# One pass for the last layer's norm, the addition of x and the attention rows of a graph network kernel

**Profile.** One profiled execution on the slowest core, in us unless ns is written; L12 is line 12 of the kernel. 1 busy time (PEld: TensorE's weight loads), 2 busy tenths in 40 slices (PEclk: granted clock), 3 DMA queues, 4 the chain that ended last, 5 costly groups with the idle time before them and its releaser, 6 DMA issues. The chain is left out here.

```text
span 6517.8 us, 60301 instructions
## 1 busy us (share of the span) xinstructions
PE 3532.3 (54%) x11172; PEld 2655.2 (41%) x11173; DVE 2715.0 (42%) x6807; ACT 2015.6 (31%) x4828; POOL 4169.6 (64%) x4384
## 2 busy tenths in 40 slices
PE   5212555556555555555665565555634666666520
PEld 3212444445444444444444454444423444444310
DVE  9893333335433333533333343333355122222226
ACT  6002333334333333433333343333331111111100
POOL 0015777777677777277777637777735777777771
PEclk9555777778777777877777777777766888888755
DMA  1003333333333333233333323333314122222244
GB/s 55 0 26 113 105 105 105 105 105 98 106 105 105 105 105 105 81 105 105 105 105 105 92 91 105 105 105 105 105 56 128 37 42 42 42 42 42 42 109 154
DMA packets 322264, 569.27 MB, mean 87 GB/s; under 512 B 85192, under 2 KB 213616, under 8 KB 322016
## 3 DMA queue, kind: packets, MB, share of 16 engines
q0 software_dynamic: 189632, 431.11, 24.6%
q1 hardware_dynamic: 132512, 136.89, 6.3%
HBM read 487.05 MB, written 80.66 MB: 87 GB/s over the span
## 5 line engine op out<-in xcount | busy, mean ns | idle before, releaser
L977 POOL DMA_INDIRECT region<-gnn_table,gnn_idx x3136 | 2976.3, 949 | 1236.7 <-issue 954.8
L1090 PE MATMUL g_ps<-region,g_hot 128*128 x6656 | 2332.2, 527 | 1623.3 <-SPq L956 1589.3
L1090 PEld LDWEIGHTS g_ps<-region,g_hot 128*128 128x128 f32 x6656 | 1794.7, 276 | 2160.8 <-issue 1778.8
L1157 DVE TENSOR_TENSOR region<-region,g_ps 128x256 f32 x3328 | 1399.5, 421 | 2432.1 <-PE g_ps L1090 1980.1
L988 ACT ACTIVATE g_away<-iota_f,gnn_node 128x128 f32<-128x128 f32 x3328 | 1017.2, 388 | 2469.4 <-PE g_ps L1090 2456.5
L1481 POOL DMA_INDIRECT x_got<-gat_table,gat_idx x1024 | 981.7, 959 | 312.2 <-issue 312.2
L1542 PE MATMUL x_ps<-region 128*128 128x448 f32 x896 | 409.4, 617 | 387.9 <-ACT region L1592 383.0
L994 ACT ACTIVATE g_hot<-g_away 128x1024 f32<-128x1024 f32 x416 | 439.6, 1057 | 13.1
L1542 PEld LDWEIGHTS x_ps<-region 128*128 128x128 f32 x896 | 194.1, 220 | 590.2 <-ACT region L1592 402.7
L1645 DVE TENSOR_TENSOR x_e<-x_got,x_adst 128x128 f32<-128x128 f32 x32 | 9.5, 296 | 957.8 <-DMA x_got<-gat_table,gat_idx 957.8
L1554 PE MATMUL x_ps<-region 128*128 128x256 f32 x1568 | 345.8, 381 | 25.4 <-DVE region L1675 25.4
(11 more groups left out here) (346 smaller groups left out, 2021.0 us busy)
## 6 DMA issues: line engine op xcount, KB each, us to landing
region<-gnn_table,gnn_idx POOLq DMA_INDIRECT x3136, 2.8
gnn_table<-region SPq DMA_DIRECT2D x28, 896.0 KB, 4.4
y<-region SPq DMA_DIRECT2D x28, 896.0 KB, 4.3
region<-y SPq DMA_DIRECT2D x28, 896.0 KB, 11.4
x_got<-gat_table,gat_idx POOLq DMA_INDIRECT x1024, 2.4
res<-x_run SPq DMA_DIRECT2D x32, 384.0 KB, 2.7
region<-in_x SPq DMA_DIRECT2D x7, 896.0 KB, 10.3
a_xg<-in_x SPq DMA_DIRECT2D x7, 896.0 KB
```

The lines of the kernel that those rows point to most:

```text
L977: gp.indirect_dma_start(out=got[:, n % GOT_RING, :], out_offset=None, in_=table, in_offset=bass.IndirectOffsetOnAxis(ap=t.gnn_idx[:, n:n + ...
L1090: last = nc.tensor.matmul(half(4 * k, j), hot[:, k, j, :], got[:, bass.ds(slot[j], 1), :].rearrange("p a b -> p (a b)"), start=True, stop= ...
L1157: ins = v.tensor_tensor(m, m, half(4 * k, j), ALU.add)
```

**Timings so far.**

| what | us |
|---|---|
| median of three executions | 6515.38 |
| the profiled execution | 6519.63 |
| its span in the trace | 6517.8 |
| GpSimd (POOL) busy in the span | 4169.6 |
| VectorE (DVE) busy | 2715.0 |
| ScalarE (ACT) busy | 2015.6 |
| last scatter to the slots starts | 5001.01 |
| first VectorE instruction of the experts' stage | 5011.26 |

**Task.**

```python
for l in range(4):
    ...
    z = relu((h + msg) @ Wl[l] + bl[l] + global_ctx)
    mu = mean(z, axis=-1); var = var(z, axis=-1)
    h = (z - mu) * rsqrt(var + EPS) * gamma[l] + beta[l]
x = x + h                                   # x1
y = layernorm(x)                            # no gamma, no beta
hh = (y @ W_gat).reshape(M, HEADS, NUM_EXPERTS)
a_src = (hh * att_src).sum(-1); a_dst = (hh * att_dst).sum(-1)
...                                         # attention over 131072 edges, experts on y, x + out
```

**Change tried.** The pass at the end of `gnn_layers` is gone. `attention_rows` goes over the groups once, with straight code in place of the loops of ScalarE and TensorE: ScalarE applies the relu, then scales by the inverse deviation with the shift as bias; VectorE multiplies by gamma in one wide instruction; GpSimd adds beta to x, four groups ahead at most; VectorE adds the two (x1) and takes the statistics; ScalarE applies the second norm, TensorE turns it. `t.h` no longer exists, `t.yT` lies where it was, and the matmul with `W_gat` reads `t.yT` in place of a second copy. The experts' buffers `hidden` and `staged` move into the first half of the region. The beginning of the diff's core is the removed pass; the loads on SyncE, which now bring gamma, beta and four groups of x ahead, are left out.

```diff
@@ gnn_layers @@
-            relu(LAYERS - 1, 0)
-            for i in range(NG):
-                if i + 1 < NG:
-                    relu(LAYERS - 1, i + 1)
-                root(LAYERS - 1, i)
...
-            def finish(i):
-                g = (LAYERS - 1) * NG + i
-                zi = z[:, i % 2, :, :]
-                ve.wait_ge(relu_done, SET + g + 1)
-                group_statistics(v, ch, zi, s, var_ready)
-                group_inverse(ve, v, ch, s, std_ready, g)
-                for j in range(GRP):
-                    last = v.scalar_tensor_tensor(zi[:, j, :], zi[:, j, :], s.mv[:, j, 0:1], gam[:, :], ALU.subtract, ALU.mult)
-                ch.link(last)
-                for j in range(GRP):
-                    last = v.scalar_tensor_tensor(t.h[:, i * GRP + j, :], zi[:, j, :], s.rstd[:, j:j + 1], bet[:, :], ALU.mult, ALU.add)
-                last.then_inc(relu_used, 1)
-
...
-            for i in range(NG):
-                finish(i)
-            ve.wait_ge(relu_used, SET + NG)
...
@@ attention_rows @@
         def _(gp):
-            for i in range(NG):
+            def add_beta(i):
+                gp.wait_ge(x_in[i % AHEAD], 16 * (i // AHEAD + 1))
+                xi = xg[:, i % AHEAD, :, :]
+                gp.tensor_tensor(xi, xi, wide(bet), ALU.add).then_inc(x_ready, 1)
+
+            def scatter(i):
                 gp.wait_ge(rows_made, SET + i + 1)
                 for b in range(i * GRP, (i + 1) * GRP):
                     gp.indirect_dma_start(out=slots, out_offset=bass.IndirectOffsetOnAxis(ap=t.start_slot[:, b:b + 1], axis=0),
                                           in_=t.rows[:, b, ROW:TROW], in_offset=None,
                                           bounds_check=COLS * P - 1, oob_is_err=False).then_inc(slots_out, 16)
+
+            gp.wait_ge(affine_in, 32)
+            for i in range(NG):
+                add_beta(i)
+                if i > 3:
+                    scatter(i - 4)
+            for i in range(NG - 4, NG):
+                scatter(i)
             gp.wait_ge(slots_out, 16 * NB)
...
-            def normalise(i):
-                h = t.h[:, group(i), :]
-                ve.wait_ge(x_in, (i + 1) * 16)
-                v.tensor_tensor(h, h, xg[:, :, :], ALU.add).then_inc(x1_ready, 1)
+            def inverse(k, i):
+                group_inverse(ve, v, stat, s[k], std_ready[k], i)
+                v.scalar_tensor_tensor(shift[:, k, :], s[k].mv[:, :, 0], -1.0, s[k].rstd[:, :], ALU.mult, ALU.mult).then_inc(inverse_ready[k], 1)
+
+            def layer_statistics(i):
+                ve.wait_ge(relu_done, SET + i + 1)
+                if i > 0:
+                    ve.wait_ge(scaled, SET + i)
+                group_statistics(v, stat, z[:, i % HELD, :, :], s[0], var_ready[0])
+
+            def add_rows(i):
+                zi, xi = z[:, i % HELD, :, :], xg[:, i % AHEAD, :, :]
+                ve.wait_ge(scaled, SET + i + 1)
+                if i == 0:
+                    ve.wait_ge(affine_in, 32)
+                stat.link(v.tensor_tensor(zi, zi, wide(gam), ALU.mult))
+                ve.wait_ge(x_ready, SET + i + 1)
+                v.tensor_tensor(xi, zi, xi, ALU.add).then_inc(x1_ready, 1)
                 ve.wait_ge(x1_ready, SET + i + 1)
-                group_statistics(v, stat, h, s, var_ready)
-                group_inverse(ve, v, stat, s, std_ready, i)
-                ve.wait_ge(turned, SET + i)
-                for j in range(GRP):
-                    last = v.tensor_scalar(norm[:, j, :], h[:, j, :], s.mv[:, j, 0:1], s.rstd[:, j:j + 1],
-                                           ALU.subtract, ALU.mult)
-                last.then_inc(norm_ready, 1)
+                if i > 0:
+                    ve.wait_ge(norm_ready, SET + i)
+                group_statistics(v, stat, xi, s[1], var_ready[1])
...
-            ve.wait_ge(weights_in, 48)
-            normalise(0)
-            for i in range(NG - 1):
-                normalise(i + 1)
-                rows_of(i)
-            rows_of(NG - 1)
+            for i in range(NG + 3):
+                if i < NG:
+                    layer_statistics(i)
+                if 0 <= i - 1 < NG:
+                    add_rows(i - 1)
+                if i < NG:
+                    inverse(0, i)
+                if 0 <= i - 1 < NG:
+                    inverse(1, i - 1)
+                if i >= 3:
+                    rows_of(i - 3)
 
         @block.scalar
         def _(act):
-            def root(i):
-                act.wait_ge(var_ready, SET + i + 1)
-                nc.scalar.activation(s.std[:, :], s.var[:, :], ACT.Sqrt).then_inc(std_ready, 1)
+            def relu(i):
+                if i >= HELD:
+                    act.wait_ge(turned, SET + i - HELD + 1)
+                for j in range(GRP):
+                    b = i * GRP + j
+                    last = nc.scalar.activation(z[:, i % HELD, j, :], t.msg[:, b, :], ACT.Relu, scale=t.dinv[:, b:b + 1])
+                last.then_inc(relu_done, 1)
+
+            def root(k, i):
+                act.wait_ge(var_ready[k], SET + i + 1)
+                nc.scalar.activation(s[k].std[:, :], s[k].var[:, :], ACT.Sqrt).then_inc(std_ready[k], 1)
+
+            def scale(i):
+                act.wait_ge(inverse_ready[0], SET + i + 1)
+                for j in range(GRP):
+                    zj = z[:, i % HELD, j, :]
+                    last = nc.scalar.activation(zj, zj, ACT.Identity, scale=s[0].rstd[:, j:j + 1], bias=shift[:, 0, j:j + 1])
+                last.then_inc(scaled, 1)
+
+            def normalise(i):
+                act.wait_ge(inverse_ready[1], SET + i + 1)
+                for j in range(GRP):
+                    last = nc.scalar.activation(z[:, i % HELD, j, :], xg[:, i % AHEAD, j, :], ACT.Identity,
+                                                scale=s[1].rstd[:, j:j + 1], bias=shift[:, 1, j:j + 1])
+                last.then_inc(norm_ready, 1)
 
             def turn(i):
                 act.wait_ge(turned, SET + i + 1)
-
-                act.wait_ge(made, SET + i)
-                nc.scalar.activation(normT[:, :, :, :].rearrange("p a b c -> p (a b c)"), both(0), ACT.Copy).then_inc(turned_sb, 1)
                 for k in range(DC):
-                    last = nc.scalar.activation(
-                        t.yT[:, k, bass.ds(i * (GRP * P), GRP * P)].rearrange("p (a b) -> p a b", b=P),
-                        both(0).rearrange("p (a b c) -> p a b c", b=DC, c=P)[:, :, k, :], ACT.Copy)
+                    last = nc.scalar.activation(t.yT[:, k, i * (GRP * P):(i + 1) * (GRP * P)], pair(k), ACT.Copy)
                 last.then_inc(turned_sb, 1)
 
-
-            root(0)
-            with act.Fori(0, NG - 1) as i:
-                turn(i)
-                root(i + 1)
-            turn(NG - 1)
+            relu(0)
+            for i in range(NG + 2):
+                if i >= 2:
+                    turn(i - 2)
+                if i + 1 < NG:
+                    relu(i + 1)
+                if i < NG:
+                    root(0, i)
+                if 0 <= i - 1 < NG:
+                    root(1, i - 1)
+                if i < NG:
+                    scale(i)
+                if 0 <= i - 1 < NG:
+                    normalise(i - 1)
 
         @block.tensor
         def _(pe):
             pe.wait_ge(weights_in, 48)
-            with pe.Fori(0, NG) as i:
+            for i in range(NG):
                 pe.wait_ge(norm_ready, SET + i + 1)
-                pe.wait_ge(turned_sb, SET + i * 2)
-                for j in range(GRP):
-                    for k in range(DC):
-                        last = nc.tensor.transpose(half(0, j)[:, k * P:(k + 1) * P], norm[:, j, k * P:(k + 1) * P], t.ident_f[:, :])
+                pe.wait_ge(turned_sb, SET + i)
+                for k in range(DC):
+                    for j in range(GRP):
+                        last = nc.tensor.transpose(pair(k)[:, j * P:(j + 1) * P], z[:, i % HELD, j, k * P:(k + 1) * P], t.ident_f[:, :])
                 last.then_inc(turned, 1)
-                pe.wait_ge(turned_sb, SET + i * 2 + 1)
+                pe.wait_ge(turned_sb, SET + i + 1)
                 pe.wait_ge(rows_made, SET + i)
                 for j in range(GRP):
+                    b = i * GRP + j
                     for k in range(DC):
-                        last = nc.tensor.matmul(ps[:, 4, j * HE:(j + 1) * HE], normT[:, j, k, :], w[:, k, :], start=(k == 0), stop=(k == DC - 1))
+                        last = nc.tensor.matmul(ps[:, 4, j * HE:(j + 1) * HE], t.yT[:, k, b * P:(b + 1) * P], w[:, k, :], start=(k == 0), stop=(k == DC - 1))
                 last.then_inc(made, 1)
...
@@ attention_experts @@
-        hidden = second[:, 0:2 * HM * TOK].rearrange("p (a m t) -> p a m t", a=2, m=HM)
-        staged = second[:, 2 * HM * TOK:2 * HM * TOK + 2 * GRP * D].rearrange("p (k a b) -> p k a b", k=2, b=D)
+        hidden = first[:, 0:2 * HM * TOK].rearrange("p (a m t) -> p a m t", a=2, m=HM)
```

(92 more changed lines are left out.)

**After the run.** About level: a run takes 0.34% less time than it did.

The changed kernel takes 6492.49 us (median of seven executions, 6488.85 to 6496.47) where the kernel before takes 6514.31 us: 21.8 us less, ratio 0.9966 with a 95% interval of 0.9955 to 0.9978. The table answers to the one of before.

What follows compares the result with a forecast made beforehand. VectorE's two walks were taken to bound the stretch from last relu to last attention rows. Start 2.7, groups 10.9, 14.6, 79.0 and drain 23.6 made 130.8 instead of 168.4 us; 3 given back: 6481 us, 6470 to 6493 (8 in 10).

Steps and rivals of the forecast that it cites:

- What bounds the kernel, and that a cut here comes off the end: Between the last layer's relu and last attention rows, VectorE's two walks set the time; 37.6 us cut should shorten the kernel.
- ScalarE's loop paces the groups: In groups 2 to 6, ScalarE's round from norm through transposes to scaling, 15.8 us, sets the pace, not VectorE's 13.9.
- I give back 3 us: GpSimd's additions of beta, which no row prices, may disturb VectorE's reads; 3 us was allowed for this.
- Group 1: The group after group 0 in the attention rows' single pass: 14.6 us.
- ScalarE's norms priced as relus: In each group, ScalarE's norm and its scaling were put at 2.9 us each, as seven relus take.
- The drain: The last group's end: addition and statistics, inverse, norm, transposes, copies, matmuls and rows, 23.6 us together.
- The way to the other side, no overlap at all, 6553 us: Attention-row hand-overs don't overlap, each group costs its whole 28.3 us, kernel takes 6553 us; chance of slower 0.02.
- ahead of them: The beginning of the single pass: start 2.7 us, then group 0 up to its scaling 10.9 us.

**Why the prediction was right in direction and at the edge in size.**

**The main cause.** The kernel is 21.8 us faster because the two scalings of each group left VectorE and run on ScalarE beside it, within one pass. In the kernel before VectorE did nearly all of two walks, and the stage took 168.4 us. With one pass and all scalings still on VectorE, GpSimd's additions of beta left out, it took 158.3 us and the kernel 6504.8 us. With the scalings on ScalarE, also without those additions, it took 138.3 us and 6484.0 us. With the additions, as the change has them, 146.5 us. So the single pass without beta brings 10.1 us, ScalarE's share 20.0 us, and GpSimd's additions take 8.2 us back: 168.4 - 10.1 - 20.0 + 8.2 = 146.5. The parts hold in this order only: with the additions in place, the scalings on VectorE made the stage 179.6 us and the kernel 6523.9 us, so there moving them to ScalarE was worth 33.1 us.

**Where the 20.0 us lie.** Both sides without beta: with the scalings on VectorE the groups were 13.6, 16.5 and 16.5 us apart as long as no attention rows were made, against 15.0, 15.9 and 16.0 us with them on ScalarE. The later ones were 21.3, 21.1 and 18.5 us apart, against 17.0, 17.0 and 15.0, and the end behind the last first scaling's start took 40.4 us, against 32.0. There a loop runs through three engines: VectorE's attention rows come after its scalings, TensorE's matmuls wait for the rows as they share one bank, the next transposes stand behind the matmuls, and ScalarE's copies, relu and root, for which VectorE waited up to 3.5 us, behind those. How much of the 20.0 us two banks would give back with the scalings on VectorE wasn't run.

**What bounds the kernel, and that a cut here comes off the end: right.** The stage lost 21.9 us, the median 21.8.

**ScalarE's loop paces the groups: right in shape.** The forecast was 15.8 us for each of groups 2 to 6. Two groups had 16.0 and 16.2 us, two 17.9, one 15.0. In the two of 17.9 ScalarE first waited 4.29 us for transposes, where 3.36 was usual, and then 1.15 us for an instruction of VectorE that stood behind GpSimd. Without the additions they still took 17.0 us. The late transposes come from the matmuls ahead of them: these took 6.13 us where the forecast had 4.8. By an estimate from these rows, matmuls of 4.8 us would have been through at 4887.4, just before the norm ended at 4887.57, and the transposes would have been in time.

**"I give back 3 us" for GpSimd's additions: the term that was mis-sized.** The additions cost 8.2 us in the stage, and taking them out brought the kernel from 6492.5 to 6484.0 us. The same additions done on other data, with nobody waiting for them, brought it to 6494.8 us, 10.8 us above the kernel without them. The mechanism was named as a disturbance of reads; it is a full stop for some instructions: an addition of GpSimd takes 3.98 us, and a wide addition, or the addition of EPS (a constant under the root) to seven elements, on VectorE that meets it stands until it ends (2.02 us became 5.66, 0.17 became 3.09). Group 1, beside four additions in a row, took 20.7 us where 14.6 was forecast. The Trainium skill, page "SBUF — State Buffer", section "Who interferes with whom", has the rule: a VectorE instruction with two SBUF inputs contends with a GpSimd instruction that reads SBUF, and so does one in a mode that uses both ports, for a port pair that they share, and of the latter it says "Whoever issues first gets the shared pair for the whole instruction". The trace agrees as to who was held: the wide addition (two SBUF inputs) and the small addition of EPS were, and the statistics, with one input, kept their 2.38 us. It doesn't show the mode. The wide product was never held (2.03 us at most); where it ran first, GpSimd's addition took 5.81 us.

**ScalarE's norms priced as relus: 0.65 us short each.** Seven scalings take 3.55 us, seven relus 2.89. The scaling has a shift per row besides the scale. The Trainium skill, page "ScalarE: Activation LUTs", section "What ACT_TABLE_LOAD costs", gives about 93 ns for each such operand of 128 values; the trace has (3.55 - 2.89) / 7 = 94 ns, though no run here parts that operand from the other function. Two such norms should have added 1.3 us to each group of 15.8. That one came out at 16.0 all the same is an offset: the copies, the relu, the root and the wait for the inverse, 6.5 us with the gaps in the forecast, took 5.7 us, since ScalarE's instructions overlap.

**The drain: 23.6 us forecast, 28.7 measured.** The forecast let the last transposes follow the last norm at once. They started 3.5 us late, because TensorE was still in the matmuls of the group before, and those had waited for VectorE to empty the one bank of products. That is most of the 5.1 us. Of the rest, the last norm started 10.6 us behind the last scaling in place of 9.5, as VectorE waited 2.1 us for a root that stood behind ScalarE's copies, and it took 0.65 us longer. The drain is as long in the kernel without additions (28.4 us). Giving the products two banks cut the wait to 1.3 us, but only 1.9 us of the drain, and the kernel stayed at 6495.0 us; so this order is a cost of the drain, and doesn't pace the groups as long as GpSimd's additions hold VectorE up.

**The way to the other side, no overlap at all, 6553 us:** didn't happen. ScalarE's first scalings waited 5.5 us in all seven groups together.

**What stays open.** How the 10.1 us of the single pass divide into the second barrier, the early loads and the rest, and whether anything of them is left to the single pass itself: the run that gives them leaves out beta, and VectorE's scaling and product take 2.35 + 2.02 us a group where the two instructions with gamma and beta took 2 x 2.86 before, which makes some 9.4 us in seven groups by an estimate from these rows. Nor was it run whether the two walks, with their scalings on ScalarE, would have been as fast. In the kernel before, loading x ahead brought 6510.1 us, whose interval reaches no difference; its first wait had moved to the attention weights, which stood behind two loads of x there, and both early together weren't run. Nor were two banks without the additions, where the wait that they remove would be the last one in two groups (17.0 us each).

The measured 6492.5 us lies 11.5 us above the forecast 6481, just within its range up to 6493. The terms that were short, 6.1 us in group 1, 4.1 us in groups 2 to 6, 5.1 us in the drain and 0.4 us ahead of them, make 15.7 us, of which 3 us had been given back; the kernel before was also 1.1 us faster beside this result than in the forecast's table. Nearly all errors went the same way, so little was offset. That the result is inside the range by 0.5 us, with single executions between 6488.85 and 6496.47 us, is luck.

**What to carry to other kernels.**

When VectorE sets the pace, moving whole per-row scalings to ScalarE can pay, but not their full time: they took VectorE 14 x 2.35 = 32.9 us here, and moving them gave 20 us of 158, nearly all of it where other engines waited for what VectorE did after them. Look for what stands behind the scalings in VectorE's order. Wide work moved to GpSimd isn't free beside VectorE: the kinds of VectorE instruction that were held here are the wide addition with two inputs, the per-row scaling and the small addition of a constant. Price each GpSimd instruction as a stop of those, and look for it in the mean duration of rows, since it shows as busy time and not as idle time. When an engine serves two stages in order, look at which buffer makes it start late before giving it a second one, and ask what ends the next wait.

**What the runs showed of the hardware.**

- With the scalings on VectorE, four additions of GpSimd in a row (15.85 us, so 3.96 each) let one of VectorE's seven scalings through after each addition: two ran ahead of the first, four took 4.04 to 4.16 us each in place of 0.41, and one ran behind the last. The additions lost nothing by it. Against VectorE's wide product and addition in the changed kernel GpSimd lost time too: its four additions took 19.37 us, the third 5.81 and the fourth 5.74.
- It works the other way round too: a GpSimd scatter takes 0.97 us, and those at 4888.51 and 4890.51 us in the kernel after took 1.70 and 1.75 us. VectorE's wide product ran from 4887.35 to 4889.36 and its wide addition from 4889.39 to 4891.41.
- TensorE's granted clock was lower after. Stretches in which the matmuls with `W_gat` ran, first three of the kernel before, then three of the kernel after (stretch, its length, busy us and instructions of PE, PEld, DVE, ACT and POOL, granted clock, DMA share, GB/s):

```profile
4921.00:4926.00 5.00, 4.21 (x28) 4.11 (x28) 4.92 (x15) 1.52 (x2) 0.00 (x0) 0.72 0.47 141
4965.00:4971.00 6.00, 5.78 (x28) 5.79 (x29) 4.30 (x20) 1.80 (x4) 4.48 (x6) 0.50 0.87 288
4976.00:4982.00 6.00, 5.36 (x31) 5.27 (x32) 5.48 (x26) 2.04 (x4) 4.65 (x5) 0.65 0.39 120
```

```profile
4882.00:4889.00 7.00, 6.37 (x30) 6.40 (x31) 5.16 (x19) 5.57 (x12) 4.45 (x5) 0.50 0.36 99
4900.00:4907.00 7.00, 6.44 (x31) 6.47 (x32) 5.19 (x18) 5.50 (x12) 4.59 (x5) 0.50 0.11 14
4957.00:4963.00 6.00, 5.08 (x28) 4.97 (x28) 0.36 (x2) 0.47 (x1) 4.48 (x6) 0.64 0.04 4
```

Before, such a set of 28 matmuls came every 10 to 14 us. In six of the seven the 28 matmuls took 4.2 to 4.8 us, at a clock of 0.65 to 0.73, between the two levels of 1.2 and 2.4 GHz on average; in one, 10.1 us behind the set ahead of it like two others, they took 6.15 us at 0.50, the lower level. After, the second to sixth set came 13 to 22 us apart and behind 4 to 9 us of idle time, and with the first they took 6.1 us each at 0.50; the last, 10.8 us behind the sixth, took 5.08 us at 0.64. So the lower clock came mostly with rarer work but also once without it, and what sets it isn't shown.
